# Perceiver layer: cross values on column halves, latent denominators, keys, values and maxima in other tile shapes

### What is the reference?

```python
x = x + xattn(layernorm(x), ctx)     # q,k,v,o projections, softmax over 1601 + 64 keys
x = x + attn(layernorm(x))           # c = x @ W_dkv.T (64 wide), k = c @ W_uk.T, v = c @ W_uv.T
x = x + ffn(layernorm(x))            # silu(gate) * up, then down; quantised operands
# attention, each head:
attn = softmax(scores / sqrt(d)); out = attn @ v
```

### What was edited?

The cross values take 64 queries (one sequence) as weights in place of 32. The maxima are spread by one 32-row matmul for each group, with a matrix that has a scaled one wherever row and column agree modulo 32, into four banks in place of one. Latent values and latent keys are made in tiles of 64x128 in place of 64x32. The columns of the latent scores are put in another order (head blocks before the query half), for which the mask and the head rows are permuted; with it, two denominators of 64 columns become one matmul of 128 columns.

```diff
--- before.py
+++ after.py
@@ -60,12 +60,12 @@
         w_down_q = sb("w_down_q", [P, IC, D], BF16)
         consts_sb = sb("consts_sb", [P, 2 * P + HALF + QUARTER + GH])
         ident = consts_sb[:, 0:P]
-        minus_ident = consts_sb[:, P:2 * P]
+        minus_rows = consts_sb[:, P:2 * P]
         hidden_one = consts_sb[:, 2 * P:2 * P + HALF]
         fold = consts_sb[:, 2 * P + HALF:2 * P + HALF + QUARTER]
         head_rows = consts_sb[:, 2 * P + HALF + QUARTER:2 * P + HALF + QUARTER + GH]
         ident16 = sb("ident16", [P, P], BF16)
-        hidden16 = sb("hidden16", [P, DC, 2, GH, QUARTER], BF16)
+        hidden16 = sb("hidden16", [P, DC, GH, 2, QUARTER], BF16)
         one_block = sb("one_block", [P, 3 * HD])
         ones = one_block[:, HD:HD + 1].to_broadcast([P, P])
         minus_half = sb("minus_half", [P, 1])
@@ -136,7 +137,7 @@
             return PS[:].rearrange("p (n c) -> p n c", c=BANK)[:, first:second + 1:second - first, :]
 
         def gathered_max():
-            return bank(0)[:, 448:464]
+            return PS[:, 0:4 * BANK].rearrange("p (g c) -> p g c", g=4)[:, :, 448:452]
 
         def gathered_sums():
             return bank(0)[:, 480:482]
@@ -382,11 +383,10 @@
             def sum_values(dst, p, n, start, stop):
                 chunks = range(4 * n, min(4 * n + 4, CHUNKS))
                 for c in chunks:
-                    for i in range(4):
-                        b = i // 2
+                    for b in range(2):
                         rows = mixed_sb[p % 2][b][:] if n == 3 else\
                             rows_end_sb[b][:, c - 8, :] if n == 2 else rows_sb[p % 2][b][:, c, :]
-                        mm = pe.matmul(dst[quarter(i), 0:D], prob_t[:, c, i, :], rows, start=start and c == chunks[0],
+                        mm = pe.matmul(dst[half(b), 0:D], prob_t[:, c, 2 * b:2 * b + 2, :], rows, start=start and c == chunks[0],
                                        stop=stop and c == chunks[-1], skip_group_check=True)
                 mm.then_inc(s[f"values_mm{n}"], 1)
 
@@ -460,9 +460,8 @@
                 pe.wait_ge(s["max_made0"], due(p))
                 pe.wait_ge(s["max_made1"], due(p))
                 for g in range(4):
-                    for n in range(4):
-                        mm = pe.matmul(gathered_max()[quarter(n), 4 * g:4 * g + 4], minus_ident[:, quarter(g)], max1[:],
-                                       start=True, stop=True, skip_group_check=True)
+                    mm = pe.matmul(gathered_max()[:, g, :], minus_rows[quarter(g), :], max1[quarter(g), :], start=True, stop=True,
+                                   skip_group_check=True)
                 mm.then_inc(s["max_mm"], 1)
 
             @each_pair
@@ -558,13 +557,10 @@
                 pe.wait_ge(s["o1_made"], due(p + 1))
                 if p == 13:
                     pe.wait_ge(s["hidden_made0"], due(p - 2))
-                for i in range(4):
-                    pe.matmul(bank(3)[quarter(i), 0:D], ckv_t[half(0), quarter(i)], w_ukv_sb[half(0), :],
-                              start=True, stop=True, skip_group_check=True)
+                pe.matmul(bank(3)[:, 0:D], ckv_t[half(0), :], w_ukv_sb[half(0), :], start=True, stop=True, skip_group_check=True)
                 for e in range(DC):
-                    for i in range(4):
-                        mm = pe.matmul(bank(5)[quarter(i), e * P:(e + 1) * P], w_ukv_sb[half(1), e * P + QUARTER * i:e * P + QUARTER * (i + 1)],
-                                       ckv_t[half(1), :], start=True, stop=True, skip_group_check=True)
+                    mm = pe.matmul(bank(5)[:, e * P:(e + 1) * P], w_ukv_sb[half(1), e * P:(e + 1) * P], ckv_t[half(1), :],
+                                   start=True, stop=True, skip_group_check=True)
                 mm.then_inc(s["kv2_mm"], 1)
 
             @each_pair
@@ -589,8 +585,9 @@
                     for n in range(2):
                         for g in range(4):
                             for r in range(2):
-                                b, k, at = g // 2, g % 2, (2 * e + n) * P
-                                mm = pe.matmul(banks[r][quarter(g), at:at + P], q2_t[half(r), e, quarter(2 * b + n)],
+                                b, k = g // 2, g % 2
+                                block = banks[r][quarter(g), e * D:(e + 1) * D].rearrange("p (x n k) -> p n x k", n=2, x=GH)[:, n]
+                                mm = pe.matmul(block, q2_t[half(r), e, quarter(2 * b + n)],
                                                k_heads[half(r), e, b, :, quarter(k)], start=False,
                                                stop=(e == DC - 1 and n == 1), skip_group_check=True)
                 mm.then_inc(s["scores2_mm"], 1)
@@ -619,21 +616,20 @@
                 pe.wait_ge(s["prob2_t_made1"], due(p))
                 if p == 0:
                     pe.wait_ge(s["zeros_made"], 1)
-                prob_h = prob2_t[:].rearrange("p r (e n c t q) -> p (r e) n c t q", e=DC, n=2, c=DC, t=2)
+                prob_h = prob2_t[:].rearrange("p r (e t c x) -> p (r e) t c x", e=DC, t=2, c=DC)
+                prob_n = prob2_t[:].rearrange("p r (e t x) -> p (r e) t x", e=DC, t=2)
                 for c in range(DC):
                     for t in range(2):
                         for b in range(2):
                             for j in range(4):
                                 at = t * D + (4 * c + j) * QUARTER
                                 pe.matmul(pv_banks(b)[quarter(j), c * HALF:(c + 1) * HALF], v_heads[p % 2][half(b), at:at + QUARTER],
-                                          prob_h[half(b), j, :, c, t, :], start=(t == 0), stop=(t == 1), skip_group_check=True)
-                for c in range(DC):
-                    for t in range(2):
-                        for b in range(2):
-                            for j in range(4):
-                                mm = pe.matmul(pv_banks(b)[quarter(j), P + c * HALF:P + (c + 1) * HALF],
-                                               one_block[half(b), HD * (1 - t):HD * (1 - t) + QUARTER], prob_h[half(b), j, :, c, t, :],
-                                               start=(t == 0), stop=(t == 1), skip_group_check=True)
+                                          prob_h[half(b), j, t, c, :], start=(t == 0), stop=(t == 1), skip_group_check=True)
+                for t in range(2):
+                    for b in range(2):
+                        for j in range(4):
+                            mm = pe.matmul(pv_banks(b)[quarter(j), P:2 * P], one_block[half(b), HD * (1 - t):HD * (1 - t) + QUARTER],
+                                           prob_n[half(b), j, t, :], start=(t == 0), stop=(t == 1), skip_group_check=True)
                 mm.then_inc(s["o2_mm"], 1)
 
             @each_pair
@@ -874,7 +870,7 @@
             @each_pair
             def cross_minus_max(p):
                 dve.wait_ge(s["max_mm"], due(p))
-                dve.tensor_reduce(minus_max[:], gathered_max().rearrange("p (g i) -> p i g", i=4), AX.X, ALU.min)\
+                dve.tensor_reduce(minus_max[:], gathered_max().rearrange("p g i -> p i g"), AX.X, ALU.min)\
                     .then_inc(s["minus_max_made"], 1)
 
             @each_pair
@@ -1339,7 +1335,7 @@
             act.wait_ge(s["consts_in"], 16)
             act.copy(ident16[:], ident).then_inc(s["consts_made"], 1)
             for e in range(DC):
-                mask = hidden_one.rearrange("p (n k) -> p n k", n=2).unsqueeze(2).to_broadcast([P, 2, GH, QUARTER])
+                mask = hidden_one.rearrange("p (n k) -> p n k", n=2).unsqueeze(1).to_broadcast([P, GH, 2, QUARTER])
                 act.copy(hidden16[:, e], mask).then_inc(s["consts_made"], 1)
             def step(t):
                 cross_exp(t - 9)
@@ -1613,12 +1609,12 @@
     old_key = row[:, None] % HALF // QUARTER * QUARTER + np.arange(QUARTER)[None, :]
     consts = np.zeros((P, 2 * P + HALF + QUARTER + GH), np.float32)
     consts[:, 0:P] = np.eye(P)
-    consts[:, P:2 * P] = np.eye(P) * (-1.0 / D ** 0.5)
+    consts[:, P:2 * P] = (row[:, None] % QUARTER == row[None, :] % QUARTER) * (-1.0 / D ** 0.5)
     for n in range(2):
         at = 2 * P + QUARTER * n
         consts[:, at:at + QUARTER] = np.where(old_key > QUARTER * n + row[:, None] % QUARTER, HIDDEN, 0.0)
     consts[:, 2 * P + HALF:2 * P + HALF + QUARTER] = row[:, None] % QUARTER == np.arange(QUARTER)[None, :]
-    consts[:, 2 * P + HALF + QUARTER:] = row[:, None] // HD % GH == np.arange(GH)[None, :]
+    consts[:, 2 * P + HALF + QUARTER:] = row[:, None] // HD % GH == np.array([0, 2, 1, 3])[None, :]
 
     def twice(w):
```

### What does the profiler show before the change?

The page is one execution under the profiler, slowest core; times in us unless marked ns, Lnnn a source line. Parts: engine busy times, 40 slices in busy tenths (PEclk is TensorE's granted clock), DMA queues, the critical chain, the costliest instruction groups (busy, mean ns, idle before and its releaser), DMA issues.

```text
span 512.7 us, 19050 instructions
## 1 busy us (share of the span) xinstructions
PE 438.5 (86%) x8324; PEld 292.2 (57%) x8324; DVE 315.2 (61%) x635; ACT 197.6 (39%) x475; POOL 193.0 (38%) x300
## 2 busy tenths in 40 slices
PE   0879999789989999998969789798999999986753
PEld 0455566557566757685755646465575756653521
DVE  0223366457776677775737646484766868887862
ACT  1332233324252536362513425224353535444532
POOL 2102454152535262626233262232632634534521
PEclk9979999899999999999979989898999999998976
DMA  8999999967199878787594977586397352100000
GB/s 328 396 400 359 356 378 346 359 219 267 51 356 332 316 243 280 279 286 271 196 354 163 376 266 234 220 311 242 113 350 231 99 197 67 52 13 2 14 10 20
DMA packets 49313, 119.89 MB, mean 234 GB/s; under 512 B 4560, under 2 KB 31696, under 8 KB 48848
## 3 DMA queue, kind: packets, MB, share of 16 engines
q1 hardware_dynamic: 49232, 118.69, 65.8%
HBM read 116.57 MB, written 2.10 MB: 231 GB/s over the span
## 4 chain that ended last, share of the span: by engine, by line
PE 79%; issue 8%; DVE 4%; DMA 4%; ACT 2%; POOL 1%; SPq 1%; POOLq 0%; DVEq 0%; ACTq 0%
PE PS L378 18%; PE PS L389 17%; PE PS L365 10%; PE PS L371 8%; PE PS L395 5%; PE PS L593 3%; PE PS L719 2%; PE PS L359 2%; PE PS L634 2%; PE PS L628 2%; DMA mixed_sb<-in_ctx_tail 1%; PE PS L535 1%; DMA x_ln<-in_x 1%; DMA out<-y_sb 1%; PE PS L708 1%
## 5 line engine op out<-in xcount | busy, mean ns | idle before, releaser
L378 PE MATMUL PS<-ctx_t_sb,q_t 128*32 128x417 f32 x1024 | 97.9, 523 | 2.4 <-issue 1.0
L193 POOL TENSOR_TENSOR k_heads<-k_t,consts_sb 128x512 f32<-128x512 f32 x32 | 34.4, 1084 | 105.2 <-ACT k_t L1267 105.2
L1240 ACT ACTIVATE prob<-PS,minus_max 128x417 f32<-128x417 f32 x64 | 38.1, 607 | 75.8 <-DVE minus_max L877 75.8
L378 PEld LDWEIGHTS PS<-ctx_t_sb,q_t 128*32 128x32 f32 x1024 | 34.3, 112 | 55.7 <-issue 53.1
L389 PE MATMUL PS<-rows_sb,prob_t 128*32 128x256 f32 x1024 | 62.5, 387 | 0.0
L1423 POOL TENSOR_SCALAR var_eps<-mean_var 128x1 f32<-128x1 f32 x48 | 10.7, 222 | 126.7 <-DVE mean_var L845 126.6
L389 PEld LDWEIGHTS PS<-rows_sb,prob_t 128*32 128x32 f32 x1024 | 37.0, 112 | 17.3 <-issue 3.6
L976 DVE RECIPROCAL o_t<-PS 128x256 f32<-128x256 f32 x16 | 28.1, 1758 | 26.4 <-PE PS L634 26.2
L1428 POOL TENSOR_SCALAR xn<-x,mean_var,rstd 128x256 f32<-128x256 f32 x32 | 40.2, 1258 | 2.2
L1309 ACT ACTIVATE hidden<-hidden,numbers 128x1024 f32<-128x1024 f32 x16 | 18.4, 1149 | 58.4 <-DVE numbers L1051 58.4
L849 DVE STREAM_TRANSPOSE prob_t<-prob 128x1024 f32<-128x1024 f32 (+1 forms) x32 | 32.9, 1035 | 3.8 <-ACT prob L1240 2.5
(11 more groups left out here) (134 smaller groups left out, 940.5 us busy)
## 6 DMA issues: line engine op xcount, KB each, us to landing
rows_sb<-in_ctx_rows SPq DMA_DIRECT2D x64, 512.0 KB, 7.7
ctx_t_sb<-in_ctx_old SPq DMA_DIRECT2D x32, 834.0 KB, 9.6
ctx_t_sb<-in_ctx_new SPq DMA_DIRECT2D x32, 770.0 KB, 11.4
rows_end_sb<-in_ctx_rows SPq DMA_DIRECT2D x32, 512.0 KB, 6.1
x_ln<-in_x SPq DMA_DIRECT2D x16, 128.0 KB, 10.6
last_sb<-in_ctx_last SPq DMA_DIRECT2D x32, 64.0 KB, 9.3
mixed_sb<-in_ctx_tail SPq DMA_DIRECT2D x32, 64.0 KB, 6.2
x_res<-in_x SPq DMA_DIRECT2D x16, 128.0 KB, 7.9
```

The costliest lines, as they stand in the source:

```text
L193: return eng.tensor_tensor(dst, src.rearrange("p (b k) -> p b k", b=2).unsqueeze(2).to_broadcast([P, 2, GH, HALF]), head_rows.unsqueeze(1) ...
L378: mm = pe.matmul(bank(i)[quarter(g), 0:SLOTS], q_t[:, d, quarter(i)], ctx_t_sb[p % 2][b][:, g, d, :], start=(d == 0), stop=(d == DC - 1))
L1240: ins = act.activation(prob[:, i, 1:1 + SLOTS], bank(i)[:, 0:SLOTS], ACT.Exp, bias=minus_max[:, i:i + 1], scale=1.0 / D ** 0.5, accum_out= ...
```

### How long did it take before?

| | before |
|---|---|
| time, median of 3 | 510.27 us |
| profiled execution's own time | 514.56 us |
| its span | 512.7 us |
| mean granted TensorE clock | 0.951 |
| TensorE matmul busy | 438.5 us (86%), 8324 instructions |
| TensorE weight load busy | 292.2 us (57%), 8324 instructions |
| VectorE busy | 315.2 us (61%), 635 instructions |
| ScalarE busy | 197.6 us (39%), 475 instructions |
| GpSimd busy | 193.0 us (38%), 300 instructions |
| DMA | 119.89 MB, mean 234 GB/s |

### What happened to the run time?

Faster: a run takes 5.3% less time than it did.

The changed kernel takes 482.73 us (median of 4 runs, 481.17 to 484.47) against 509.56 us (507.69 to 512.74): the ratio is 0.947, 95% interval 0.940 to 0.953.

A forecast was written before the change was run, and what follows sets the result against it. TensorE was taken to bound the kernel: 12 us of its work saved (0.73 us a pair, 16 pairs) plus 4 us of "issue", less some 4 us of returning waits, gave 12 us net and 498 us, range 485 to 512.

The forecast's parts named there:

- TensorE bounds the kernel, so work taken from it counts nearly in full: Whole kernel: TensorE holds 79% of the chain of waits, "issue" another 8%; savings count unless another engine takes over.
- Values on halves save 0.15 us a pair: Cross values: 26 groups a pair go from 224 ns to at best 217 ns each, 0.15 us saved.
- The feared loss: Cross values: two 64-column tiles losing half their overlap would add 2.9 us a pair, kernel about 540 us; slower 0.10.
- Short tiles are paced by the number of instructions, so fewer save 0.26 us at the denominators and 0.27 us at the maxima: Short stages: instruction count sets the pace, so fewer passes save 0.26 us and about 0.27 us a pair.
- The first term: Latent values and denominators: 32 passes of 128 columns replace 64 of 64, 0.44 us instead of 0.70, 0.26 us saved.
- The second: Maxima: 32 passes become 8, about 0.27 us saved a pair.
- 0.05 us of gain: Latent keys and values: 0.59 us becomes 0.43 if row halves overlap, 0.65 if issue order delays; 0.05 us counted.
- the sum of 12 us: TensorE work in all changed stages: 0.73 us saved a pair over 16 pairs, 12 us.
- A quarter of the instructions gone is worth 4 us of "issue": Instruction fetch: about 2,000 of 8,324 matmuls go with their weight loads; 4 us of 41 us "issue" counted.
- Some 4 us come back as waits of other engines: Order of all engines, laid for the old lengths: some 4 of the 16 us return as waits, 12 us net.

### Why the prediction had the direction right and the cause wrong

**The main cause.** The gain of 27 us is time in which TensorE waited for its own instructions, and the half clock behind those waits. They come in pages of 256 (16,384 bytes) on a DMA queue of their own, beside the transfers of the context. In the kernel before, latent values and denominators ran 256 instructions in 1.41 us, and 48 more instructions behind them in 0.59 us; the next page's fetch began, in the median, 3.1 us after the entry into a page, and TensorE went on 2.3 to 2.7 us after its start. With one denominator matmul in place of two, and short maxima and latent keys and values, no page runs in under 4.3 us between 60 and 400 us; TensorE's idle time put down to "issue" fell from 31.0 to 6.0 us, and its time at half clock between 40 us and the last stages from 23.9 us to none. TensorE's own work did not shrink: with the context's transfers cut to a fifth it was busy 422.9 us before and 429.0 us after. With full transfers the matmuls of before kept it busy 438.5 us, 15.6 us more than that, and those of after 430.0 us. Of the 15.6 us, half clock can account for up to 12 (an estimate: half of 23.9 us). So the 33.9 us between the two profiled spans are, in round figures, 25 us of waits and 15 us of that slower running, less 6 us of added work.

**What shows it.** With each context transfer cut to about a fifth, the old kernel took 471.92 us and the changed one 473.81 us: with little data on the DMA engines there is nothing to gain. With only the maxima changed, the kernel took 523.31 us, longer than before; with 32 small matmuls ahead of the first stage, which move the page limits by half a page and change nothing else, it took 491.23 us.

**TensorE bounds the kernel, so work taken from it counts nearly in full.** The first half held (TensorE is 85% of the chain of waits after), but no work was taken from it: some 6 us were added.

**Values on halves save 0.15 us a pair.** They cost time. The sum counted 61 passes in 3.41 us, and 64 ran there: four column tiles already kept the pace of full width (216 ns a group of four, where a full-width pass takes 217 ns), so there was nothing to save. Eight chunks take 3.67 us from first start to last end in either form, but in the new form less of that lies over the stages before and behind: with the values alone on halves, TensorE's busy time rose from 438.5 to 444.6 us and the kernel took 514.11 us, 1.1% more than before. Their 832 matmuls fewer did shorten the waits for instructions, by 4 us there (31.0 to 26.8). With this part alone put back the changed kernel took 482.03 us, the time of the whole change, with 6 us more of such waits and 3.5 us less of work: the two effects about cancel. The feared loss, half of the overlap inside a stretch and 2.9 us a pair, did not come.

**Short tiles are paced by the number of instructions, so fewer save 0.26 us at the denominators and 0.27 us at the maxima.** The first term measured 0.12 us (1.41 to 1.29 us). The second measured about nothing: the new form takes 0.33 us on the chain, the old took 0.29 us. The old passes started some 11 ns apart though one lasted 174 ns, so their number cost little; in the new form one lasts 257 ns, and a weight load, now of 128 columns, 182 ns in place of 111. Latent keys and values lost 0.06 us (0.59 to 0.65 us) where 0.05 us of gain was counted. So the sum of 12 us was wrong in kind: with each context transfer cut to about a fifth, where the waits are small on both sides, the changed kernel is not faster at all.

**A quarter of the instructions gone is worth 4 us of "issue".** This is the step that failed. The term was taken as proportional to the number of instructions and cut to a tenth of the 41 us on the chain; it was 25 us of idle TensorE, with some 15 us of slower running beside it, more than the whole gain foreseen. It was also put in the wrong place: the row of the denominators had 11.1 us of idle time with no releaser but "issue", and those waits stand at the limits of instruction pages. What counts is where a page limit falls in a dense stretch: moving the limits by half a page, with the work the same, took 32 us off (523.31 to 491.23 us). The half clock behind the long waits was in the PEclk line of the profile's page and was not counted.

**Some 4 us come back as waits of other engines.** Nothing of that size is seen: TensorE's waits for other engines and transfers came to 39.3 us before and 39.1 us after.

Two errors met: 12 us of work that was not saved, and waits, with their half clock, that were and were priced at 4 us. That the forecast came within 15 us of the time is luck, and no sign that its sum was sound.

**What stays open.** Latent keys and values alone were not run. The denominators alone took 488.99 us, some 20 us below the kernel before; how the remaining 7 us divide between the maxima and the latent keys and values can't be told from single runs, since each part also moves all page limits behind it. How much of the 15 us of slower running is half clock was not measured either.

### What carries over to other kernels?

Where idle time of an engine has no releaser but "issue", count its instructions from the start, matmuls, weight loads and waits on semaphores together: if the idle stretches stand at one place modulo 256, the engine waits for its own program, and what helps is to thin the densest stretch or quieten the transfers beside it, rather than to cut instructions where each already takes long: there 832 matmuls fewer brought no time. A change that moves such limits can move the time by 6% with the same work (523.31 to 491.23 us here, from half a page), so a part that seems to help or hurt should be timed at a second alignment before it is believed. And a long wait can be paid again in clock (six of the seven of 1.86 us or more here): read the PEclk line beside the waits.

### What did the runs show of the hardware that was not expected?

- Data transfers hold up the fetch of instructions: with full transfers it began 3.1 us (median) after the entry into a page, with a fifth of the data 0.8 us, while the packet itself took about 1 us in both.
- In a wait of 4.11 us the granted clock fell to 0.50, where it stayed for 6.8 us (eight matmuls took 1.87 us in place of 0.98 us). In the kernel before, 23.9 us between 40 and 431 us ran at that level.
- A column tile's width made no difference to streaming: two tiles of 64 columns and four of 32 both step every 216 ns. At the edges of a stretch it did: with the values alone on halves, the way from the end of a pair's scores to the stage behind its values took 6.02 us in place of 5.61 us.
- Thirty-two matmuls at the start whose results nobody reads made a kernel 32 us faster (523.31 to 491.23 us), by moving the limits of its instruction pages.
